# Two-layer graph attention on 8 cores: the second layer's own masks loaded by a DMA of their own and turned by GpSimd, not derived by VectorE from the adjacency ring

**Trace summary.** How to read it: one execution, slowest core, us unless ns; L and a number is a source line. 1 busy time by engine, 2 the same in 40 slices (tenths; PEclk the granted TensorE clock), 3 DMA queues, 4 the chain that set the end, 5 groups by cost and what they waited for, 6 DMA issues and landing times.

```text
span 472.4 us, 10599 instructions; the slowest of 8 cores (468.7 to 472.4 us)
## 1 busy us (share of the span) xinstructions
PE 439.4 (93%) x4059; PEld 366.4 (78%) x4059; DVE 436.2 (92%) x1098; ACT 345.2 (73%) x661; POOL 80.0 (17%) x118
## 2 busy tenths in 40 slices
PE   8797999978999999999999999999999999983797
PEld 8644666857888887888888888888888888983575
DVE  2889979998999999999999999999999987989984
ACT  1243669885998889798979797979797935646570
POOL 1135400101212110001110101010101001448200
PEclk9989999998999999999999999999999999998899
DMA  7927300543466563647474747464747015700001
GB/s 176 285 44 104 71 3 0 75 73 48 70 98 95 78 114 77 91 91 104 73 122 72 109 76 114 69 120 62 130 62 129 1 46 141 185 13 1 2 0 37
DMA packets 31443, 38.48 MB, mean 81 GB/s; under 512 B 1920, under 2 KB 22304, under 8 KB 31392
## 3 DMA queue, kind: packets, MB, share of 16 engines
q0 software_dynamic: 9360, 22.16, 32.6%
q1 hardware_dynamic: 21264, 14.69, 11.1%
q10 hardware_dynamic: 768, 0.95, 0.9%
HBM read 56.11 MB, written 3.83 MB: 127 GB/s over the span
## 4 chain that ended last, share of the span: by engine, by line
DVE 52%; ACT 25%; PE 12%; issue 7%; DMA 3%; POOL 0%; SPq 0%; ACTq 0%; DVEq 0%; POOLq 0%
DVE work L830 14%; DVE work L712 10%; ACT work L445 8%; ACT work L453 8%; PE acc L226 5%; PE acc L1317 4%; DMA work<-in_x 3%; DVE mix L869 2%; ACT hrow L391 2%; DVE work L962 2%; DVE work L984 2%; ACT ht L400 2%; DVE hparts L706 2%; DVE stats L893 2%; DVE mix L855 2%
## 5 line engine op out<-in xcount | busy, mean ns | idle before, releaser
L1191 PE MATMUL acc<-yv,work 128*128 128x258 f16 x1352 | 170.8, 273 | 6.2 <-DVE mix L869 6.2
L1203 PE MATMUL acc<-yv,work 128*128 128x257 f16 x1352 | 170.8, 274 | 1.5 <-DVE work L712 1.4
L830 DVE SCALAR_TENSOR_TENSOR work<-work,kgcol 128x256 f32<-128x256 f32 x338 | 155.3, 468 | 0.0
L1191 PEld LDWEIGHTS acc<-yv,work 128*128 128x128 f16 x1352 | 130.2, 97 | 26.8 <-DVE mix L869 8.3
L1203 PEld LDWEIGHTS acc<-yv,work 128*128 128x128 f16 x1352 | 131.6, 98 | 20.7 <-DVE work L712 2.3
L445 ACT ACTIVATE work<-work,bcol 128x256 f32<-128x256 f32 x338 | 141.8, 502 | 4.4 <-DVE work L712 4.0
L712 DVE TENSOR_TENSOR work<-work 128x1280 f16<-128x1280 f32 (+1 forms) x65 | 99.3, 1527 | 1.5 <-ACT work L453 1.5
L453 ACT ACTIVATE work<-work 128x1280 f16<-128x1280 f32 (+1 forms) x65 | 85.0, 1307 | 17.1 <-DVE work L830 17.1
L318 POOL DMA_DIRECT2D work<-in_strips x65 | 34.9, 537 | 267.6 <-PE acc L1203 144.1
L226 PE MATMUL acc<-whi,ht 128*128 128x512 f16 (+3 forms) x224 | 42.0, 278 | 5.9 <-DVE ht L700 3.0
L1317 PE MATMUL acc<-work 128*128 128x257 f16 (+1 forms) x208 | 26.6, 283 | 10.5 <-DVE work L984 9.3
(11 more groups left out here) (159 smaller groups left out, 534.9 us busy)
## 6 DMA issues: line engine op xcount, KB each, us to landing
work<-in_strips POOLq DMA_DIRECT2D x52, 320.0 KB, 5.4
work<-in_strips POOLq DMA_DIRECT2D x13, 384.0 KB, 4.5
xin<-in_x SPq DMA_DIRECT2D x13, 256.0 KB, 6.3
work<-h_rows SPq DMA_DIRECT2D x2, 1536.0 KB, 11.5
h_rows<-hparts SPq DMA_DIRECT2D x13, 128.0 KB, 1.8
work<-in_x SPq DMA_DIRECT2D x2, 768.0 KB, 15.3
work<-in_x SPq DMA_DIRECT2D x1, 1280.0 KB, 17.0
h_rows<-whi SPq DMA_DIRECT2D x7, 128.0 KB, 2.3
```

The lines of the kernel that those rows point to most:

```text
L830: v.scalar_tensor_tensor(out=w, in0=w, scalar=kgcol[:, j:j + 1], in1=a_ring[:, k % AR, j - a, :], op0=ALU.min, op1=ALU.mult).then_inc(mask ...
L1191: nc.tensor.matmul(bank_a(i)[:, 0:D + 2], a_ring[:, k % AR, j - a, c], yv[:, j, (Y_HI, Y_LO)[q], :], start=(j == 0 and q == 0), stop=(j == ...
L1203: mm = nc.tensor.matmul(bank_w(i)[:, 0:D + 1], x_ring[:, k % XR, q, j - a, c], yv[:, j, (V_HI, V_CROSS)[q], 0:D + 1], start=(j == 0 and q ...
```

**Timings so far.**

| what | value |
|---|---|
| time, median of 3 | 475.37 us (474.79 to 475.85) |
| the profiled execution's own time | 474.17 us |
| span of its slowest core | 472.4 us (all cores 468.7 to 472.4) |
| mean granted TensorE clock of that core | 0.986 |
| TensorE busy | 439.4 us (93%) |
| VectorE busy | 436.2 us (92%) |
| ScalarE busy | 345.2 us (73%) |
| GpSimd busy | 80.0 us (17%) |
| chain that ended last | DVE 52%, ACT 25%, PE 12%, issue 7%, DMA 3% |

**Computes.**

```python
# x (3327, 256) f32, adj (3327, 3327) of 0 and 1
h = relu(layernorm(x))
# layer 0, all rows are needed by every core
h0 = h @ W_sa
e = where(adj != 0, exp(-leaky_relu(s_left[:, None] + s_right[None, :], 0.01)), 0)
x_a = (e / (sum(e, 1) + 1e-5)) @ h0
x_b = adj @ (h @ W_gcnb) + b_gcnb
x = x + sigmoid(attn_a * x_a + attn_b * x_b)
# layer 1, a core needs its own 416 rows of the scores only
h = relu(layernorm(x))
g = h @ edge_w
e = where(adj > 0, g @ g.T, -9e15)
x = x + (adj * (softmax(h @ node_w, 0) * softmax(e, 1))) @ (h @ weight) + bias
```

**Modification.** VectorE's mask operation is gone, and so are the waits for it ahead of reusing a ring slot. When GpSimd has issued the adjacency load of chunk 10, it issues two more DMAs on the same queue, which bring the own columns (256 of strip 0, 160 of strip 1, all 26 tiles, f16) straight into `mask1`, in runs of 512 and 320 bytes. Ahead of chunk 15 it waits for them, and then turns them in place, two tiles at a time, in 13 operations behind the loads of chunks 15, 16, 20, 21, 25, 26, 30, 31, 35, 36, 40, 41 and 45. `mask1` is declared bf16; the masks are multiplied and shifted as before, in the same buffer that was loaded. The readers wait for 13 counts rather than for 10.

```diff
+        MASK_AT = {k: n for n, k in enumerate([k for k in range(3 * CPS, NK) if k % CPS < 2][:T // 2])}
+        MASKS = len(MASK_AT)
-        OWN_CHUNKS = -(-OWN // SW) * CPS
...
                 if k >= AR:
                     pool.wait_ge(chunk_done, k - AR + 1)
                     pool.wait_ge(mask_ok, e_count(k - AR))
-                    if k - AR < OWN_CHUNKS:
-                        pool.wait_ge(mask1_ok, k - AR + 1)
                 pool.dma_start(a_ring[:, k % AR, 0:z - a, :], strips[s, :, a:z, :]).then_inc(adj_ready[k % AR], 16)
...
             for k in range(AR, NK):
                 load_adj(k)
+                if k == 2 * CPS:
+                    for n in range(UT):
+                        w = min(SW, OWN - n * SW)
+                        pool.dma_start(mask1[:, :, n * SW:n * SW + w], strips[n, :, :, 0:w]).then_inc(mask1_loaded, 16)
+                if k in MASK_AT:
+                    pool.wait_ge(mask1_loaded, 16 * UT)
+                    m = mask1[:, 2 * MASK_AT[k]:2 * MASK_AT[k] + 2, :]
+                    nc.gpsimd.tensor_scalar(m, m, MASKED, -MASKED, ALU.mult, ALU.add).then_inc(mask1_ok, 1)
...
-                if k < OWN_CHUNKS:
-
-                    w = min(SW, OWN - s * SW)
-                    v.tensor_scalar(mask1[:, a:z, s * SW:s * SW + w], a_ring[:, k % AR, 0:z - a, 0:w], MASKED, -MASKED, ALU.mult, ALU.add).then_inc(mask1_ok, 1)
...
-            pe.wait_ge(mask1_ok, OWN_CHUNKS)
+            pe.wait_ge(mask1_ok, MASKS)
```

More of the change, by code:

```diff
@@ L191, in build @@
         q_mm, q_hi, q_lo = sem("q_mm"), sem("q_hi"), sem("q_lo")
-        mask1_ok, rows_loaded, rows_ones = (sem(n) for n in ("mask1_ok", "rows_loaded", "rows_ones"))
+        mask1_ok, mask1_loaded, rows_loaded, rows_ones = (sem(n) for n in ("mask1_ok", "mask1_loaded", "rows_loaded", "rows_ones"))
         sc_mm, mx_ok = sem("sc_mm"), sem("mx_ok")
@@ L358, in less_biggest @@
                 nc.gpsimd.tensor_tensor(sc[h][:, a:z], sc[h][:, a:z], off[h].unsqueeze(1).broadcast_to([P, z - a, WIDTH[h]]), ALU.add).then_inc(odd_sub_ok, 1)
-            pool.wait_ge(mask1_ok, OWN_CHUNKS)
+            pool.wait_ge(mask1_ok, MASKS)
             for n, (h, a, z) in enumerate(SCORES):
```

**Forecast.** TensorE, otherwise full, could win only its 4.2 us of waits for VectorE in strips 0 and 1; less 0.7 us for disturbance, 3.5 us won, so 471.9 us was predicted, range 469.8 to 476.5 us.

**After the run.** Slower: a run takes 2.3% more time than it did.

The changed kernel takes 486.27 us (median; from 486.0 to 486.6 us) against 475.47 us before: 1.0227 times as long, 95% interval 1.021 to 1.0245. It was forecast faster, at 471.9 us, and is 11 us slower.

The account below looks back on a forecast made before the run.

Parts of the forecast that it names:

- The gain: Strips 0 and 1: 5.78 us of mask operations leave VectorE; TensorE wins at most 4.2 us, carried to the end.
- TensorE's waits for VectorE in strips 0 and 1: TensorE's direct waits there: 2.8 us for the end of strip 0, 1.4 us for the low parts, 4.2 us together.
- the larger of the two waits: TensorE's wait for VectorE at the end of strip 0, 2.8 us, counted as winnable.
- The price of GpSimd's operations: 13 operations on GpSimd, some 1.8 us each, 23 us in all, where GpSimd is idle most of the time.
- all disturbance: Allowance of 0.7 us for disturbance of VectorE and of the loads, subtracted from the gain.
- The late load: Chunk 11's load, behind the masks (in at 114 us), lands some 3 us later, just when VectorE comes to it.
- the rate: Masks take about 20 us, by a load of 1,536 KB in runs of 512 bytes that lands in 11.5 us.
- TensorE's lag behind VectorE: At chunk 11's load TensorE is still some microseconds behind VectorE, so a small lateness is covered.
- The rival that was named: Short runs take say 40 us on GpSimd's queue, chunks 11 to 14 queue, engines starve: about 481 us; slower 0.18.

**Why the prediction was wrong.**

The main cause: VectorE, which had no idle time behind strip 0 (busy for 120.00 of 120 us from 160 us on), was made to wait by both new parts. The burst of two mask DMAs ahead of chunk 11's adjacency load costs 7.2 us (with the DMAs and no turning the kernel takes 1.0072 of the time before, with neither 0.9921), and GpSimd's 13 turning operations cost up to 8.3 us (482.23 us with the turning alone, 473.9 us without it, both with the same memset). The removal from VectorE gives back 3.8 us. -3.8 + 7.2 + 8.3 = 11.7 us against the measured 10.8 us; by the intervals of the ratios the second and third term can each be some 2 us off, so that the sum fits so closely is in part luck. In the changed kernel the first turning operation falls into VectorE's wait and holds nothing, and the other 12 hold VectorE by 7.2 to 7.6 us.

**The gain was right in size, but in part by luck.** The forecast took TensorE's waits for VectorE in strips 0 and 1 as the bound, 4.2 us of the 5.78 us of mask operations. With the operations removed and nothing put in their place (the mask buffer filled at the kernel's very start) the kernel takes 0.9921 (0.9894 to 0.9949) of the time, 3.8 us less, and the gain is kept to the end: 224.4 us between the loads of chunks 17 and 64, before and with the removal alone. But the larger of the two waits, 2.8 us for the end of strip 0, did not go; 2.2 or 2.3 us of it stand on every core with the removal alone:

```profile
PE acc L1187 <- DVE mix L865: 2.2, 1, 2.2
```

So only 2.0 us of the 4.2 us of waits went (0.6 us of this one, and the 1.4 us for the low parts). A third wait of the kernel before, which the forecast had left out, went with them:

```profile
PE acc L226 <- DVE yv L747: 0.8, 1, 0.8
```

That makes 2.8 us; where the last 1.0 us comes from stays open.

**The price of GpSimd's operations was the term that failed most.** The forecast priced them as GpSimd's own time (23 us, in its idle time) and allowed 0.7 us for all disturbance. The time on GpSimd was near (21.3 us in 13 operations), but by luck, as an operation that meets nothing takes 0.88 us and the rest is waiting for VectorE; and it is beside the point: each operation costs VectorE 0.62 us on average (8.1 us over 13 with the turning alone). The same forecast had said that VectorE is busy in 120.00 of 120 us, so 13 x 0.62 = 8.1 us had nowhere to go. The trace of the kernel before had shown the effect in small, beside GpSimd's addition of kept rows:

```profile
118.00 0.47 DVE L830 SCALAR_TENSOR_TENSOR work<-work,kgcol 128x256 f32<-128x256 f32 x1
118.15 0.90 POOL L324 TENSOR_TENSOR whi<-xin,vecs 128x256 f32<-128x256 f32 x1 [0.69 <-DVE xin L890]
...
118.73 0.61 DVE L830 SCALAR_TENSOR_TENSOR work<-work,kgcol 128x256 f32<-128x256 f32 x1
```

The bounding operation that meets GpSimd's takes 0.61 us, its neighbour 0.47 us. That could have been looked for before the work was called free. After the change the one behind a turning operation takes 1.10 us against 0.47 us. The Trainium skill (SBUF — State Buffer, "Who interferes with whom") says that a VectorE instruction with two inputs in SBUF contends with a GpSimd instruction that reads SBUF, not with one that only writes it, and that VectorE's 2-port modes contend with GpSimd in general; whoever comes second waits for the whole instruction. By that rule each turning operation delays VectorE by what is left of it when VectorE's next two-input operation comes. The trace agrees on all sides: 1.10 us behind the turning, 0.74 us (unchanged) for an operation with two inputs in SBUF beside GpSimd's memset, and 3.86 us instead of 0.11 us for a small copy beside that memset, ended when the memset ended.

**The late load was seen, but its size and its cover were both wrong.** The forecast had the masks in at 114 us, 20 us after the issue, and chunk 11's load some 3 us later, with TensorE's lag behind VectorE to cover a small lateness. In the trace the masks land at 113.4 and 123.0 us, and chunk 11's load, issued at 98.19 us, at 125.2 us; VectorE waits for it for 6.6 us. First, the rate was taken from a load that is another kind: f16 rows, moved as they are on SyncE's queue. The masks lie in HBM in f32 (not in f16, as the description of the change has it) and are made 16-bit on the way, which the page of before already hinted at (56.11 MB read from HBM while the DMAs moved 38.48 MB); the change adds 61.65 - 56.11 = 5.54 MB of HBM reads for 2.77 MB of masks. How much of the time the conversion costs wasn't separated. With the same bytes in long runs the masks still take 23.0 us; short runs make it 26.3 us. The Trainium skill (DMA: Bandwidth & Descriptors, "SWDGE vs HWDGE vs iDMA") says that a conversion during a DMA is possible only on DMAs issued from GpSimd; no run here shows that, and loading the masks on SyncE's queue wasn't tried. Second, the lag didn't cover it: with the masks in long runs VectorE waits only 2.0 us, and it costs 1.9 us between the loads of chunks 12 and 17 (26.9 us, against 25.0 us with the turning and no mask DMAs). In the changed kernel its 6.6 us reached TensorE as stalls (2.5 us for the low parts and 2.8 us for the end of strip 1), and behind the stalls TensorE's granted clock was 0.50 for 4 us; 7.6 us were lost between the loads of chunks 12 and 17, 6.4 us of them with the DMAs alone.

**The rival that was named had the right side and half of the mechanism.** It was the short runs, at 40 us, with a time of 481 us. The burst took 26 us, not 40, and alone it gives 479.1 us. With the same bytes in 13 pieces, each behind one ring load, no load is late (25.0 us between the loads of chunks 12 and 17, as before) and the kernel takes 1.0091 (1.0062 to 1.012) of the time. The other 7 to 8 us, the turning, no rival had.

Left open: how much of the masks' 23.0 us is the conversion from f32.

**What to carry to other kernels.**

Work moved from a full engine to an idle one isn't free where the two hold each other up: look in the trace for the full engine's operation beside one of the idle engine's, compare it with its neighbour, and multiply by the number of new operations. A large DMA on a queue that also feeds a ring holds up the next ring load (here it landed 2.2 us behind the masks): compare the landing with the time at which that load is needed, take the rate from the same queue and the same kind of transfer, and cut the DMA into pieces behind the ring's loads if it doesn't fit. A wait that an operation stands ahead of isn't yet a wait that goes away with it: here 2.2 us of 2.8 us stayed. A filler put into an experiment has its own price, and its trace should be read before its time is.

**What the hardware showed that was not expected.**

- A GpSimd operation over 832 bf16 elements a partition (0.88 us at its shortest, up to 2.44 us where it met VectorE's long subtraction) cost VectorE 0.62 us on average, 8.1 us for 13 of them, 1.7% of the kernel.
- A GpSimd memset of 9.11 us, which reads nothing, held a VectorE copy of 2 elements a partition for 3.86 us, until its own end, while a VectorE operation with two inputs in SBUF beside it kept its 0.74 us.
- 2,704 KB from f32 in HBM to bf16, on GpSimd's queue in the middle of the kernel, took 23.0 us in long runs and 26.3 us in runs of 512 and 320 bytes. Issuing its two DMAs took GpSimd 1.07 us and 2.96 us.
